# Null keys as two more columns of each probability tile, fillers among the null keys' products, and a new order of the engines' work

**Profiler page.** How to read it: one execution, slowest core, us unless ns; L and a number is a source line. 1 busy time by engine, 2 the same in 40 slices (tenths; PEclk the granted TensorE clock), 3 DMA queues, 4 the chain that set the end, 5 groups by cost and what they waited for, 6 DMA issues and landing times.

```text
span 132.3 us, 2859 instructions; the slowest of 8 cores (127.4 to 132.3 us)
## 1 busy us (share of the span) xinstructions
PE 117.9 (89%) x872; PEld 83.6 (63%) x872; DVE 97.1 (73%) x359; ACT 91.1 (69%) x283; POOL 51.5 (39%) x62
## 2 busy tenths in 40 slices
PE   5967998799999996999999999999999999969930
PEld 2322437336885565688887688979799598447610
DVE  3420699907899999984898895799978676585772
ACT  3205869159999899788999898898874664364321
POOL 0028504705801893589039583074156100200010
PEclk9999999559999999999999999999999999999995
DMA  5699876000000000000000000000000000000000
GB/s 46 124 179 347 262 151 149 13 5 0 2 0 0 0 5 0 0 0 0 7 0 2 0 5 0 0 5 0 2 7 0 20 0 2 5 0 0 20 21 21
DMA packets 5967, 4.64 MB, mean 35 GB/s; under 512 B 1856, under 2 KB 5056, under 8 KB 5952
## 3 DMA queue, kind: packets, MB, share of 16 engines
q1 hardware_dynamic: 5520, 4.26, 13.8%
q10 hardware_dynamic: 432, 0.20, 0.6%
HBM read 4.20 MB, written 0.26 MB: 34 GB/s over the span
## 4 chain that ended last, share of the span: by engine, by line
PE 69%; DVE 15%; DMA 7%; issue 4%; ACT 3%; SPq 1%; ACTq 0%; DVEq 0%
PE ps L474 12%; PE ps L518 8%; DMA wqk<-w_kv 7%; PE ps L545 7%; PE ps L530 6%; PE ps L562 6%; PE ps L500 5%; PE ps L492 5%; PE ps L603 4%; PE ps L585 3%; PE ps L593 2%; DVE xmax L1022 2%; DVE nulld L979 2%; DVE pr_second L971 2%; PE ps L428 1%
## 5 line engine op out<-in xcount | busy, mean ns | idle before, releaser
L474 PE MATMUL ps<-wqk,xnT 128*128 128x512 f32 x32 | 18.4, 694 | 3.1 <-DVE xnT L912 2.2
L1532 POOL TENSOR_TENSOR qk<-qk,rn 128x1024 f32<-128x1024 f32 x8 | 15.1, 1902 | 13.5 <-DVE rn L839 13.4
L1541 POOL TENSOR_TENSOR pr_second<-pr_second,rden 128x512 f32<-128x512 f32 x12 | 12.3, 1039 | 15.0 <-DVE rden L990 15.0
L1267 ACT ACTIVATE qk<-ps 128x512 f32<-128x512 f32 x14 | 8.2, 588 | 10.3 <-PE ps L474 10.3
L1309 ACT ACTIVATE pr_second<-pr_second,nmin 128x256 f32<-128x256 f32 (+1 forms) x32 | 14.1, 447 | 0.3 <-DVE nmin L971 0.3
L518 PE MATMUL ps<-kT,qT 64*128 64x128 f32 (+1 forms) x128 | 13.1, 339 | 0.0
L545 PE MATMUL ps<-pT,val 128*64 128x128 f32 x192 | 12.9, 278 | 0.0
L971 DVE CUSTOM_DVE_ANT_0 pr_second<-ps,alibi,nullmin 128x256 f32<-128x256 f32 (+1 forms) x32 | 11.6, 413 | 0.8 <-PE ps L518 0.8
L474 PEld LDWEIGHTS ps<-wqk,xnT 128*128 128x128 f32 x32 | 6.2, 216 | 9.5 <-issue 6.8
L518 PEld LDWEIGHTS ps<-kT,qT 64*128 64x128 f32 x128 | 9.7, 187 | 3.6 <-issue 2.4
L545 PEld LDWEIGHTS ps<-pT,val 128*64 128x64 f32 x192 | 10.3, 137 | 2.5 <-issue 2.3
(11 more groups left out here) (141 smaller groups left out, 278.6 us busy)
## 6 DMA issues: line engine op xcount, KB each, us to landing
wqk<-w_q SPq DMA_DIRECT2D x2, 256.0 KB, 6.3
wqk<-w_kv SPq DMA_DIRECT2D x2, 256.0 KB, 9.4
wv<-w_kv SPq DMA_DIRECT2D x1, 512.0 KB, 10.4
pr_second<-wqT SPq DMA_DIRECT2D x1, 512.0 KB, 7.4
wo<-wout SPq DMA_DIRECT2D x1, 512.0 KB, 5.0
kT<-w1b SPq DMA_DIRECT2D x1, 258.0 KB, 4.0
xin<-x SPq DMA_DIRECT2D x2, 128.0 KB, 5.5
kT<-w2T SPq DMA_DIRECT2D x1, 256.0 KB, 4.3
```

The lines of the kernel that those rows point to most:

```text
L474: pe.matmul(ps('qk', QK_CHUNKS * n + c)[:], xnT[n][:, tok], wqk[:, col], start=True, stop=True).then_inc(qk_ready, 1)
L1532: pool.tensor_tensor(v, v, rn[:, NT * n + t, H * k:H * (k + 1)].unsqueeze(2).broadcast_to([P, H, DH]), ALU.mult).then_inc(qk_normed, 1)
L1541: pool.tensor_tensor(pr[u][:, hs, :], pr[u][:, hs, :], rden[:, u, hs].unsqueeze(2).broadcast_to([P, heads, P * (t + 1)]), ALU.mult).then_i ...
```

**Starting point.**

| what | before |
|---|---|
| time, median of 3 | 149.49 us (134.8 to 149.83) |
| time of the profiled execution | 134.13 us |
| its span (slowest core) | 132.3 us (cores 127.4 to 132.3) |
| TensorE busy | 117.9 us (89%) |
| VectorE busy | 97.1 us (73%) |
| ScalarE busy | 91.1 us (69%) |
| GpSimd busy | 51.5 us (39%) |
| chain that ended last | PE 69%, DVE 15%, DMA 7%, issue 4%, ACT 3% |

**Reference program.**

```python
q, k = l2norm(q) * q_scale, l2norm(concat([null_k, k])) * k_scale
v = concat([null_v, v])
sim = einsum('bhid,bhjd->bhij', q, k) * 8.0          # j runs over 2 null keys and 256 keys
sim = sim - abs(cols - (rows + 2)) * slopes          # ALiBi
sim = where(cols > rows + 2, -max, sim)              # causal
out = einsum('bhij,bhjd->bhid', softmax(sim), v) @ w_out
x = layernorm(x + out)
x = layernorm(x + cross_attention(x, ctx))           # 16 heads of 8
x = layernorm(x + (x @ W1.T + b1) @ W2.T + b2)
```

**Patch.** The null scores are written behind the keys' columns of each probability tile, so that the tile of a head has 128 + 2 or 256 + 2 columns. One exponential covers both, and its sum is the whole denominator. GpSimd multiplies the null columns of a unit in one operation (`norm_nulls`). The null scores are made per unit in place of per batch. Four fillers stand among the null keys' products. A layernorm of a single tile makes its Newton step with three `tensor_scalar` (`newton_column`). All engines' lists and the PSUM banks are in a new order; 23 `keep_warm` products stand where 39 did.

```diff
-        pr_second = sb("pr_second", [P, H, SEQ])
-        pr = [val[1][:].rearrange("p t (h k) -> p (t h) k", k=P), pr_second[:],
...
+        pr_second = sb("pr_second", [P, H * (SEQ + NULLS)])
+        def probabilities(flat, keys):
+            return flat[:, 0:H * (keys + NULLS)].rearrange("p (h k) -> p h k", k=keys + NULLS)
+        pr = [probabilities(val_flat[1], P), probabilities(pr_second, SEQ), probabilities(qk_flat[0], SEQ),
+              probabilities(pr_second, P)]
...
             def merged_nulls():
                 for c in range(HP):
                     pair = slice(2 * NULLS * c, 2 * NULLS * (c + 1))
                     mm = pe.matmul(ps('wn', 0)[:, pair], wqT_s[:, c, :], nkT[:, pair], start=True, stop=True)
+                    if c % 2 == 0:
+                        pe.matmul(ps('wn', 0)[:, SEQ:2 * SEQ], warm[:, 0:P], warm[:, 0:SEQ], start=True, stop=True)
...
             def turn_nulls(u):
-                pe.wait_ge(pnn_ready, 2 * (u + 1))
+                pe.wait_ge(pnn_ready, u + 1)
...
             project_qk(0, 4)
+            project_v(0, 0)
             project_qk(0, 5)
-            project_v(0, 0)
             project_qk(0, 6)
-            project_v(0, 1)
             project_qk(0, 7)
             turn_null_keys()
-            project_v(0, 2)
+            project_v(0, 1)
             merged_nulls()
             xn_turn(1)
+            project_v(0, 2)
             project_nulls(0)
             project_qk(1, 0)
...
+            def newton_column(y0, v, tmp, res):
+                steps.mark(dve.tensor_scalar(tmp, y0, -0.5, y0, ALU.mult, ALU.mult))
+                steps.wait(dve)
+                steps.mark(dve.tensor_scalar(tmp, v, EPS, tmp, ALU.add, ALU.mult))
+                steps.wait(dve)
+                return dve.tensor_scalar(res, tmp, 1.5, y0, ALU.add, ALU.mult)
...
-            def null_scores(n):
-                both = slice(NT * n, NT * (n + 1))
...
+            def null_scores(u):
+                b, t = UNITS[u]
+                k, keys = NT * b + t, P * (t + 1)
+                nulls = pr[u][:, :, keys:keys + NULLS]
...
+                steps.mark(dve.tensor_tensor(nullmul[:, k, :].rearrange("p (h n) -> p h n", n=NULLS), ..., ALU.mult))
+                steps.wait(dve)
+                steps.mark(dve.tensor_tensor(nulls, nullmul[:, k, :].rearrange("p (h n) -> p h n", n=NULLS), ..., ALU.add))
                 steps.wait(dve)
+                dve.tensor_reduce(nullmin[:, k, :], nulls, AX.X, ALU.min).then_inc(nulls_scored, 1)
...
-            def null_shift(u, g):
...
             def denominators(u, g):
-                steps.mark(dve.tensor_reduce(den[:, u, hs], dparts[:, u, hs, :], AX.X, ALU.add))
-                steps.wait(dve)
                 dve.reciprocal(rden[:, u, hs], den[:, u, hs]).then_inc(rden_ready, 1)
-                dve.wait_ge(rden_ready, 2 * u + g + 1)
-                dve.tensor_tensor(pnn[:, u, ns].rearrange("p (h n) -> p h n", n=NULLS), dparts[:, u, hs, 1:1 + NULLS],
...
                     act.activation(pr[u][:, h, :], pr[u][:, h, :], ACT.Exp, bias=nmin[:, u, h:h + 1], scale=-1.0,
-                                   accum_out=dparts[:, u, h, 0:1]).then_inc(exp_done, 1)
-            def null_exponentials(u, g):
...
+                                   accum_out=den[:, u, h:h + 1]).then_inc(exp_done, 1)
...
+            def norm_nulls(u):
+                keys = P * (UNITS[u][1] + 1)
+                pool.wait_ge(rden_ready, 2 * u + 2)
+                pool.tensor_tensor(pnn[:, u, :].rearrange("p (h n) -> p h n", n=NULLS), pr[u][:, :, keys:keys + NULLS],
+                                   rden[:, u, :].unsqueeze(2).broadcast_to([P, H, NULLS]), ALU.mult).then_inc(pnn_ready, 1)
```

More of the change, by code:

```diff
@@ L54 @@
     'nkT': '1',
[L55 to L77, removed]
+    'wn': '6',
+    'nullv': '2',
+    'ctx': '20',
+    'ffn': '37',
+    'xnT': '30',
+    'qk': '1260104705700414',
+    'nullraw': '36',
+    'v': '35742713',
+    'qkT': '6314527524327746',
+    'scores': '720621432135754216630271',
+    'probsT': '077660533414036506713761',
+    'pv': '00515006',
+    'pnT': '1663',
+    'y': '1742',
+    'x1T': '7450',
+    'xs': '64520765',
+    'xqT': '7600',
+    'xsT': '24451760',
+    'xpv': '7546',
+    'xoT': '3477',
+    'y2': '0130',
+    'x2T': '1567',
+    'h2': '6565',
 }
@@ L177, in program @@
         xnT = [sb(f"xnT{n}", [P, SEQ]) for n in range(NB)]
-        qk = [sb(f"qk{n}", [P, NT, 2 * HD]) for n in range(NB)]
+        qk_flat = [sb(f"qk{n}", [P, NT * 2 * HD + (1 - n) * NN]) for n in range(NB)]
+        qk = [flat[:, 0:NT * 2 * HD].rearrange("p (t d) -> p t d", t=NT) for flat in qk_flat]
         sq = sb("sq", [P, 2 * HD])
@@ L660, in _ @@
             turn_qk(0, 0)
-            project_qk(1, 3)
             turn_qk(0, 1)
             turn_qk(0, 2)
+            project_qk(1, 3)
             turn_qk(0, 3)
+            scores(0, 0)
             project_qk(1, 4)
-            scores(0, 0)
+            project_qk(1, 5)
             turn_qk(0, 4)
+            project_qk(1, 6)
             merge_ffn()
-            project_qk(1, 5)
             turn_qk(0, 5)
+            turn_qk(0, 6)
             scores(0, 1)
+            project_qk(1, 7)
@@ L672, in _ @@
             null_values()
-            turn_qk(0, 6)
+            turn_probs(0, 0)
+            turn_ffn()
+            turn_qk(0, 7)
             scores(1, 0)
-            project_qk(1, 6)
-            project_v(0, 3)
[L677 to L681, removed]
-            project_v(1, 0)
[L683 to L686, removed]
@@ L687, in _ @@
-            turn_qk(1, 0)
-            turn_probs(0, 3)
-            weigh_values(0, 1)
+            scores(1, 1)
+            project_nulls(1)
+            turn_qk(1, 0)
+            turn_probs(0, 1)
+            weigh_values(0, 0)
+            project_v(0, 3)
+            scores(1, 2)
+            scores(1, 3)
+            turn_probs(0, 2)
+            weigh_values(0, 1)
+            turn_probs(0, 3)
+            turn_qk(1, 1)
+            turn_nulls(0)
+            project_v(1, 0)
             project_v(1, 1)
-            scores(1, 3)
@@ L692, in _ @@
-            turn_qk(1, 1)
+            turn_probs(1, 0)
             weigh_values(0, 2)
             weigh_values(0, 3)
-            turn_nulls(0)
-            project_nulls(1)
-            turn_probs(1, 0)
+            join_heads(0, 0)
+            turn_qk(1, 2)
+            turn_qk(1, 3)
             turn_probs(1, 1)
-            join_heads(0, 0)
-            project_v(1, 2)
[L701 to L709, removed]
+            turn_qk(1, 4)
+            turn_probs(1, 2)
+            join_heads(0, 1)
+            turn_qk(1, 5)
+            turn_probs(1, 3)
+            turn_qk(1, 6)
+            project_v(1, 2)
             turn_qk(1, 7)
@@ L713, in _ @@
             scores(2, 2)
-            x1_turn(0)
+            project_v(1, 3)
             weigh_values(1, 0)
             weigh_values(1, 1)
-            turn_nulls(1)
-            cross_q(0)
+            weigh_values(1, 2)
             turn_probs(1, 4)
             turn_probs(1, 5)
-            weigh_values(1, 2)
+            context_kv()
             weigh_values(1, 3)
+            turn_nulls(1)
+            x1_turn(0)
             turn_probs(1, 6)
-            cross_scores(0)
             turn_probs(1, 7)
+            cross_q(0)
+            scores(2, 3)
+            scores(3, 0)
             weigh_values(1, 4)
@@ L729, in _ @@
             weigh_values(1, 7)
-            scores(2, 3)
+            cross_scores(0)
             join_heads(1, 0)
+            turn_probs(2, 0)
             join_heads(1, 1)
[L733 to L736, removed]
             turn_probs(2, 1)
             turn_probs(2, 2)
-            x1_turn(1)
-            scores(3, 0)
-            cross_q(1)
             turn_probs(2, 3)
-            weigh_cross_values(0)
-            cross_scores(1)
             scores(3, 1)
             turn_probs(2, 4)
-            turn_cross_out(0)
+            turn_probs(2, 5)
             weigh_values(2, 0)
@@ L751, in _ @@
             weigh_values(2, 3)
+            weigh_values(2, 4)
+            weigh_values(2, 5)
             turn_nulls(2)
-            turn_probs(2, 5)
-            merge_cross_heads(0)
-            turn_cross_probs(1, 0)
+            turn_cross_probs(0, 0)
+            x1_turn(1)
             turn_probs(2, 6)
             turn_probs(2, 7)
-            turn_cross_probs(1, 1)
-            weigh_values(2, 4)
-            weigh_values(2, 5)
+            cross_q(1)
+            turn_probs(3, 0)
+            turn_cross_probs(0, 1)
@@ L761, in _ @@
             weigh_values(2, 6)
             weigh_values(2, 7)
+            weigh_cross_values(0)
+            cross_scores(1)
             join_heads(2, 0)
+            turn_cross_out(0)
+            turn_probs(3, 1)
             join_heads(2, 1)
-            turn_probs(3, 0)
-            turn_probs(3, 1)
+            turn_probs(3, 2)
+            merge_cross_heads(0)
+            turn_probs(3, 3)
```

(271 more changed lines are left out.)

170 lines of the change are left out of this document (52 added, 118 removed).

**Estimate beforehand.** The prediction took TensorE to bound the kernel and summed 134.1 - 3 - 1.5 - 0.5 = 129.1 us. It predicted 129.5 us, range 125.5 to 134.5 us, against 134.13 us before.

**Outcome.** Change in run time: -6.8%.

The kernel after takes 125.39 us (median of four, 124.8 to 126.97). Against the kernel before, timed beside it, the ratio is 0.9317, with a 95% interval of 0.9268 to 0.9366: 6.8% faster, where 3.5% were forecast; the median lies 0.1 us under the low end of the range.

The account below looks back on a forecast made before the run.

Parts of the forecast that it names:

- TensorE bounds the kernel: Middle of the span: TensorE is busy without a gap, so work taken off other engines counts only where TensorE waits.
- 3 us for the clock: Near 22 us: fillers and a moved value projection keep most cores' clock; prize 2.4 to 4.9 us on the slowest core.
- 1.5 us for the VectorE work taken away: Shift, sum and null products go, 7.0 us, 6 us net; only the part from 44 to 54 us is on the path.
- 1 us for the null scores: On VectorE: null scores return as twelve small operations in place of six, an estimated 1 us more.
- 0.5 us for the tail: Tail: last two tiles' cross attention comes earlier, sixteen keep-warm fillers go, the normalization chain stays; 0.5 us gained.
- The strongest way to the other side: Clock drops elsewhere or in the tail, and new order makes TensorE wait: about 138 us; slower by over 2% 0.13.

**Why the prediction had the direction and half of the size.**

The forecast was 3.5% and the result 6.8%; the prediction counted 3, 1.5 and 0.5 us at three places, and put 129.5 us where its sum is 129.1, without a reason for the difference. The main cause of the measured outcome is the pair of columns and order. Told by the median core span (the spans of all cores with a mean granted clock over 0.95), the kernel took 131.1 us before and 122.6 us after. A loss near 22 us in the kernel before, where TensorE waited and its clock then fell, is 3.7 us of that: moving one VectorE operation and adding the fillers, in the old order and without the columns, gave 127.4 us. With this loss mended (in the kernel with columns in the old order on seven of eight cores), the columns in the old order took 130.1 us, the new order without the columns 128.0 us, and both together 122.6 us. So neither part gained anything by itself (2.7 and 0.6 us longer than 127.4), and together they gave 4.8, where the prediction counted 2.0 for both. The new order brings new banks, another Newton step and fewer `keep_warm` products with it, and these were not tried apart; nor was another place of the null keys' operations in the two kernels that have one part alone.

- The prediction said that TensorE bounds the kernel, so that only work it waits for counts. This held and decides the reading. In the kernel after TensorE has no wait between 30 and 100 us. Its busy time fell from 117.9 to 112.8 us, and the rest of the span from 14.4 (132.3 - 117.9) to 11.1 us (123.9 - 112.8).
- It counted 3 us for the clock, which falls on most cores near 22 us, and expected the fillers and the moved value projection to hold it. The size was near (3.7 us), the cause was half seen, so the size is in part luck. The trace already shown had it: on core 0 a one-column VectorE operation, which takes 0.15 us alone, took 1.86 us because GpSimd had started a product 0.06 us earlier, and TensorE waited 1.5 us behind it. I took the wait as given and looked only at what follows it. In the old order the fillers alone gave 0.6 us and moving the operation alone 2.2 us; the kernel after without its fillers took 122.2 us, 0.4 us less than with them. What is left to mend the loss in the kernel after is the VectorE operation, which its new list has behind the copy of the rows, and the value projection behind the turn; neither was taken out of that kernel by itself.
- It counted 1.5 us for the VectorE work taken away, namely what lies between 44 and 54 us of it. This is the step that failed most by size. I weighed the removed work in the old order, where TensorE waited 1.1 us near 52 us and 0.2 us near 93 us, 1.4 us in all. In the new order the columns, of which this work is VectorE's part, were worth 5.4 us (128.0 to 122.6): without the columns VectorE is busy 19.6 of the 20 us from 30 to 50 us and 11.5 of the 12 from 71 to 83, TensorE waits 3.7 us in five places, and it does 66 instead of 78 products between 40 and 50 us. A work list that is packed for a lighter VectorE was no better than the old one as long as VectorE was not lighter (128.0 against 127.4 us).
- It counted 1 us for the null scores, which come back as twelve small operations. They cost 2.2 us more (3.6 against 1.4 us), as small ones grow when they fall behind a GpSimd product: in the kernel after one multiplication of 0.19 us took 1.35 us, with the columns in the old order one addition of 0.19 us took 1.93 us, and with the null product on GpSimd coming late the columns cost 2.7 us there.
- It counted 0.5 us for the tail. This term was too small as well. The last unit's heads are joined by 109.0 us in the kernel before and 98.9 us after, and the tail behind them grew from 23.3 to 25.0 us. But cross attention and feed-forward of earlier tiles now lie in it, in place of sixteen fillers: without fillers TensorE is busy 9.6 us in the tail before (15.44 - 5.89) and 14.3 us after (17.77 - 3.49). So 4.7 us of work moved behind the join for 1.7 us of length, an estimated gain of 3 us. The new order without the columns has the same tail, 25.1 us; there the 3.7 us of waits used the gain up. With the columns these waits are gone, and so are the 1.4 us that the old order had; 3 and 1.4 us make most of the 4.8.
- The strongest way to the other side was that the clock falls elsewhere and the new order makes new waits, 138 us. The second half is real, for the new order without the columns (3.7 us of waits); the kernel after has none of it.

The last full join of heads in TensorE's timeline (start us, us), before on core 0 and after on core 2, shows the tail's start:

```profile
107.95 1.06 PE L562 MATMUL ps<-wo,aoT 128*128 128x128 f32 x8
```

```profile
97.81 1.06 PE L564 MATMUL ps<-wo,aoT 128*128 128x128 f32 x8
```

The tail behind it in the windows view (us; busy us and count of PE, PEld, DVE, ACT, POOL; granted clock; DMA), core 0 before, then core 2 after, each followed by TensorE's fillers alone (L635 and L637):

```profile
109.01:132.30 23.29, 15.44 (x111) 11.28 (x109) 14.75 (x57) 8.75 (x28) 1.77 (x4) 0.92 0.03 10
109.01:132.30 23.29, 5.89 (x39) 0.92 0.03 10
```

```profile
98.87:123.90 25.03, 17.77 (x119) 12.83 (x119) 19.39 (x70) 11.12 (x33) 1.77 (x4) 0.97 0.04 11
98.87:123.90 25.03, 3.49 (x23) 0.97 0.04 11
```

**What to carry to other kernels.**

When a change takes work off an engine and brings a new order of the work at once, price the work in the new order: ask which engine would set the pace there if the work were still done, since the two parts may gain nothing alone (0.6 and 2.7 us longer here) and 4.8 us together. A tail that is filled with products nobody reads has room for work from the middle: here 4.7 us of it cost 1.7. When cores that run the same program differ by several microseconds, compare their timelines where they part; a small operation whose length differs tenfold between cores (0.15 and 1.86 us here) marks a race, and its place in the list may be the cheapest thing to change. A VectorE operation with two inputs in SBUF, however small, does not belong ahead of something TensorE waits for if GpSimd may be at work then.

**What the runs showed of the hardware.**

A VectorE operation on one column took 0.15 us ahead of a GpSimd product and 1.86 us behind it, an addition of 32 columns 0.19 and 1.93 us; each time it ended within 0.05 us of the product's end. This agrees with what the Trainium skill's page "SBUF — State Buffer", section "Who interferes with whom", says of a lock that is held for a whole instruction.

The clock fell without an idle TensorE. In the kernel before with only the small VectorE operation moved and no fillers, sixteen products of 4 columns were followed by projections with no wait between; on five of eight cores the granted clock fell to 0.50 of full speed, the lower of its two levels (1.2 of 2.4 GHz), and six projections took 4.6 to 4.8 us. On the three others it stayed at the 0.81 of that execution, and they took 3.44 us. In the kernel after without fillers, which has a value projection of 512 columns in between, the clock stayed at 1.00 on all eight cores, and they took 2.82 us. So a TensorE that is busy by the profile can lose its clock all the same.
